# Layer norm, linear attention and a quantised FFN in one program: q and h kept by groups of 512 tokens, Wd narrowed in 64 transfers, more buffers, crossed products a unit later

**Profile.** The page is one execution under the profiler, slowest core; times in us unless marked ns, Lnnn a source line. Parts: engine busy times, 40 slices in busy tenths (PEclk is TensorE's granted clock), DMA queues, the critical chain, the costliest instruction groups (busy, mean ns, idle before and its releaser), DMA issues.

```text
span 2766.1 us, 36813 instructions; the slowest of 8 cores (2722.3 to 2766.1 us)
## 1 busy us (share of the span) xinstructions
PE 2559.3 (93%) x11940; PEld 1181.7 (43%) x12176; DVE 1476.7 (53%) x2157; ACT 638.3 (23%) x848; POOL 522.7 (19%) x504
## 2 busy tenths in 40 slices
PE   4989889999889889988889899999899999999999
PEld 3544333444444334433334344444344444444444
DVE  4558676665656656676775455653545222222332
ACT  3432222233442423322323233331000000000000
POOL 4545433313220000232330000000323000000000
PEclk8999999999999999999999999999999999999999
DMA  8715333479885865755566543337997545564432
GB/s 205 166 40 102 69 67 68 79 116 190 167 162 82 131 120 112 152 111 133 115 130 100 103 87 67 61 61 188 254 284 218 212 172 173 146 195 167 166 89 69
DMA packets 238074, 368.50 MB, mean 133 GB/s; under 512 B 139200, under 2 KB 149568, under 8 KB 228672
## 3 DMA queue, kind: packets, MB, share of 16 engines
q0 software_dynamic: 32112, 153.14, 29.9%
q1 hardware_dynamic: 205776, 213.00, 27.6%
HBM read 409.10 MB, written 98.57 MB: 184 GB/s over the span
## 4 chain that ended last, share of the span: by engine, by line
PE 74%; DMA 10%; DVE 9%; issue 5%; ACT 1%; POOL 1%; DVEq 0%; SPq 0%; ACTq 0%; POOLq 0%
PE ps L1426 43%; PE ps L1529 22%; PE ps L1518 6%; DMA h_scr<-hst 4%; PE ps L1393 2%; DMA x_h<-x 2%; DMA x_t<-x 1%; DVE hst L1034 1%; DMA s_scr<-xs 1%; DVE wA L903 1%; DVE sumB L876 1%; DVE m L973 1%; DMA q_scr<-qst 1%; DVE e L843 1%; DMA wB<-wu 1%
## 5 line engine op out<-in xcount | busy, mean ns | idle before, releaser
L1529 PE MATMUL ps<-wdB,hT 128*128 128x512 bf16 x2760 | 605.0, 379 | 3.0
L1426 PE MATMUL ps<-xT,wS 128*128 128x512 bf16 x2007 | 480.4, 379 | 12.6 <-ACT m4s L1266 9.7
L1529 PEld LDWEIGHTS ps<-wdB,hT 128*128 128x128 bf16 x2816 | 275.5, 98 | 332.2
L1426 PE MATMUL ps<-xT,wA 128*128 128x512 bf16 x1001 | 263.2, 407 | 93.2 <-DVE m L973 91.5
L1426 PEld LDWEIGHTS ps<-xT,wS 128*128 128x128 bf16 x2048 | 200.0, 98 | 255.2 <-issue 16.4
L1426 PE MATMUL ps<-xT,wB 128*128 128x512 bf16 x1004 | 241.7, 381 | 8.7 <-DVE pst L853 7.6
L1426 PE MATMUL ps<-sumB,wA 128*128 128x512 bf16 x1005 | 246.3, 386 | 1.0
L1141 DVE TENSOR_TENSOR fst<-ps,sdB 128x512 f32<-128x512 f32 x64 | 44.3, 692 | 374.8 <-PE ps L1529 374.8
L1426 PE MATMUL ps<-sumB,wS 128*128 128x512 bf16 x1001 | 240.7, 381 | 1.4 <-issue 0.2
L1426 PE MATMUL ps<-sumB,wB 128*128 128x512 bf16 x1002 | 239.9, 379 | 1.2
L1518 PE MATMUL ps<-woB,qT 128*128 128x512 bf16 x1003 | 222.9, 382 | 16.1 <-DVE woB L961 15.0
(11 more groups left out here) (106 smaller groups left out, 2594.9 us busy)
## 6 DMA issues: line engine op xcount, KB each, us to landing
wdB<-wd_scr POOLq DMA_DIRECT2D x24, 1408.0 KB, 12.7
wA<-wg POOLq DMA_DIRECT2D x49, 512.0 KB, 6.2
wB<-wu POOLq DMA_DIRECT2D x49, 512.0 KB, 8.9
h_scr<-hst SPq DMA_DIRECT2D x176, 128.0 KB, 6.4
wd_scr<-wd POOLq DMA_DIRECT2D x16, 1408.0 KB, 16.1
hT<-h_scr SPq DMA_DIRECT2D x16, 1408.0 KB, 8.3
x_t<-x SPq DMA_DIRECT2D x16, 1024.0 KB, 10.2
x_h<-x SPq DMA_DIRECT2D x32, 512.0 KB, 10.3
```

The source lines that it names most:

```text
L1426: ins = e.matmul(ps[bank], a[:, k, :], b[:, k, :], start=(first and k == 0), stop=(last and k == 7), skip_group_check=not (first and last))
L1529: ins = e.matmul(ps[O_BANKS[t % 8]], hT[il][:, k, :], wdB[SLOT_OF[n]][:, k, :], start=(k == 0), stop=(k == NHT - 1))
```

**Timings so far.**

- median of 3 runs: 2768.54 us (2767.05 to 2772.42)
- profiled execution's own time: 2767.69 us
- its span on the slowest core, core 6: 2766.1 us (the eight cores 2722.3 to 2766.1)
- busy: PE, DVE, ACT, POOL: 2559.3, 1476.7, 638.3, 522.7 us
- mean granted clock of TensorE on core 6: 0.973
- VectorE waiting for stores of h: 33.7 us in 6 places
- stores of h (176 of 128 KB), from issue to landing: median 6.4, longest 36.2 us
- narrowing of Wd (16 of 1408 KB), begun: from 772.8 to 1600.7 us

**Computes.**

```python
xn = layernorm(x)
Xn = layernorm(xn) * gamma + beta
Q, K, V = split(Xn @ W_in + b_in)            # 2048 -> 3 * 2048
K, V = rotary(K), rotary(V)                  # first 1024 columns, in pairs
A = 0.5 * sum_tokens(K/|K| * V/|V|) + 0.5    # one number a column
s = (A * Q) @ W_out + b_out + xn
W = lambda wq, sc: (wq - 128) * sc[:, None]  # weights come as int32
h = silu(xn @ W(wq_gate).T) * (xn @ W(wq_up).T)   # 2048 -> 5632
g = silu(h @ W(wq_down).T)                   # 5632 -> 2048
out = x + s * g
```

**Modification.** q and h are kept in DRAM and in the SBUF by groups of 512 tokens instead of 128, so a row of a store is 1,024 bytes long instead of 256, and the loads back are fewer and larger. x has six load buffers instead of three, hst has eight instead of four. Wd is narrowed in 64 transfers of 8 rows, one a unit from the twentieth gate/up unit on, instead of 16 transfers, one in every fourth unit from the third on. The crossed products of a K/V unit are computed inside the next unit, behind its L973 and its L979. The first unit waits for one plain product less before it starts. ScalarE begins the stores of h, a unit later, instead of SyncE. Loads of Wd and of h for the last stage are begun later in the output projection. The first stage's statistics are also ordered a little differently, and qst lies elsewhere. The core of the diff:

```diff
+NXT = 6
+NARROW_AT = GB + 20
...
-    at, s = {QB + 7: (0, 1, 2)}, 3
+    at, s = {QB + 5: (0, 1, 2)}, 3
...
-    q_scr = nc.dram_tensor("q_scr", [NT, 128, NKT, 128], BF16, kind="Internal").ap()
+    q_scr = nc.dram_tensor("q_scr", [4, 128, NKT, 512], BF16, kind="Internal").ap()
...
-    h_scr = nc.dram_tensor("h_scr", [NT, 128, NHT, 128], BF16, kind="Internal").ap()
+    h_scr = nc.dram_tensor("h_scr", [4, 128, NHT, 512], BF16, kind="Internal").ap()
...
-    RA = at(88, 24)
-    x_t = [RA.al(f"x_t{i}", [128, D], F32) for i in range(3)]
+    x_t = [at((88, 96, 104, 32, 40, 48)[i], 8).al(f"x_t{i}", [128, D], F32) for i in range(NXT)]
...
-    qst = [at(186 + i, 1).al(f"qst{i}", [128, 512], BF16) for i in range(4)]
+    qst = [at(166 + i, 1).al(f"qst{i}", [128, 512], BF16) for i in range(4)]
...
-    hst = [at(186 + i, 1).al(f"hst{i}", [128, 512], BF16) for i in range(4)]
+    hst = [at((186, 187, 188, 189, 166, 167, 168, 169)[i], 1).al(f"hst{i}", [128, 512], BF16) for i in range(8)]
...
-    qT = at(0, 64).al("qT", [128, NT, NKT, 128], BF16)
+    qT = at(0, 64).al("qT", [128, 4, NKT, 512], BF16)
...
-    RA = at(108, 44)
-    hT = [RA.al(f"hT{i}", [128, NHT, 128], BF16) for i in range(4)]
-    RA = at(0, 44)
-    hT += [RA.al(f"hT{i}", [128, NHT, 128], BF16) for i in range(4, 8)]
+    hT = [at((108, 0)[i], 44).al(f"hT{i}", [128, NHT, 512], BF16) for i in range(2)]
...
+        def store_cross(i):
+            _, m, p = UNITS[i]
+            for half in range(2):
+                n = 2 * p + half
+                e.wait_ge(v_x, cross_at(i) + half + 1)
+                store_pst(PST_AT[i] + 2 + half, c_scr[(m - 8) // 2, :, n * 512:(n + 1) * 512])
+
         def store_kv(i):
             _, m, p = UNITS[i]
-            q = PST_AT[i]
+            if i >= 1 and rot_odd(i - 1):
+                store_cross(i - 1)
             for half in range(2):
                 n = 2 * p + half
                 e.wait_ge(v_p, NPL + 2 * i + half + 1)
-                store_pst(q, p_scr[m, :, n * 512:(n + 1) * 512])
-                q += 1
-                if rot_odd(i):
-                    e.wait_ge(v_x, cross_at(i) + half + 1)
-                    store_pst(q, c_scr[(m - 8) // 2, :, n * 512:(n + 1) * 512])
-                    q += 1
+                store_pst(PST_AT[i] + half, p_scr[m, :, n * 512:(n + 1) * 512])
...
-                e.dma_start(q_scr[4 * n:4 * n + 4, :, m, :].rearrange("t p c -> p t c"),
-                            qst[c].rearrange("p (t c) -> p t c", t=4)).then_inc(d_qs[c], 16)
-
-        def store_h(i):
-            _, m, p = UNITS[i]
-            for half in range(2):
-                c, n = 2 * (i - GB) + half, 2 * p + half
-                e.wait_ge(v_h, c + 1)
-                e.dma_start(h_scr[4 * n:4 * n + 4, :, m, :].rearrange("t p c -> p t c"),
-                            hst[c % 4].rearrange("p (t c) -> p t c", t=4)).then_inc(d_hs[c % 4], 16)
+                e.dma_start(q_scr[n, :, m, :], qst[c]).then_inc(d_qs[c], 16)
...
-                for il in range(14):
-                    load_q(il)
+                for n in range(3):
+                    load_q(n)
...
+        load_q(3)
+        for b in range(8):
+            e.wait_ge(d_hs[b], 16 * NGU // 4)
+
+        def load_hT(g, hh):
+            for s in range(4):
+                e.dma_start(hT[g][:, s * SEG:(s + 1) * SEG, :],
+                            h_scr[2 * hh + g, :, s * SEG:(s + 1) * SEG, :]).then_inc(d_hT[g], 16)
...
-            if t in (20, 24, 28, 32):
-                load_hT((t - 20) // 4, 0)
+            if t == 36:
+                load_hT(0, 0)
...
-            if t in (51, 54, 57, 59):
-                e.wait_ge(t_y, t + 1)
-                load_hT((51, 54, 57, 59).index(t) + 4, 0)
+            if t == 60:
+                e.wait_ge(t_y, 60)
+                load_hT(1, 0)
...
-            if 24 <= t < 32:
+            if t in (27, 31):
                 e.wait_ge(t_d, t + 1)
-                load_hT(il, 1)
+                load_hT((27, 31).index(t), 1)
...
-            seg = slice(k % 4 * SEG, (k % 4 + 1) * SEG)
-            e.dma_start(wd_scr[k // 4, :, seg, :], wd4[k // 4, :, seg, :]).then_inc(d_wn, 16)
+            rows = slice(k % 16 * 8, (k % 16 + 1) * 8)
+            e.dma_start(wd_scr[k // 16, rows], wd4[k // 16, rows]).then_inc(d_wn, 16)
...
-            if i >= GB and (i - GB) % 4 == 2 and (i - GB) // 4 < 16:
-                narrow_wd((i - GB) // 4)
+            if NARROW_AT <= i < NARROW_AT + 64:
+                narrow_wd(i - NARROW_AT)
...
+            if part == 3:
+                for b in (4, 5, 6, 7):
+                    e.wait_ge(d_hs[b], 16 * NGU // 4)
             load_wo_part(1, part)
-        e.wait_ge(d_wn, 16 * 16)
+        e.wait_ge(d_wn, 16 * 64)
...
-            if t in (10, 12, 14, 28):
-                load_wd(0, (10, 12, 14, 28).index(t))
+            if t in (40, 42, 44, 46):
+                load_wd(0, (t - 40) // 2)
...
+        def crossed(i, half):
+
+            _, m, _ = UNITS[i]
+            e.wait_ge(a_e, copies_to(i) - 1 + half)
+            if half == 0:
+                cross(PST_AT[i] + 2, ps[i % 2], bvP[:, m:m + 1], c11[0], c11[1], e21)
+            else:
+                cross(PST_AT[i] + 3, ps[2 + i % 2], bkP[:, m:m + 1], c22[0], c22[1], e12)
...
+            if i >= 1 and rot_odd(i - 1):
+                crossed(i - 1, 0)
             extra(i, 1)
...
             e.tensor_tensor(m145, m45, ps[4], ALU.add).then_inc(v_m145, 1)
+            if i >= 1 and rot_odd(i - 1):
+                crossed(i - 1, 1)
...
-                q = PST_AT[i]
                 e.wait_ge(v_c11, i + 1)
-                product_a(q, i)
-                if rot_odd(i):
-                    e.wait_ge(a_e, copies_to(i) - 1)
-                    cross(q + 1, ps[i % 2], bvP[:, m:m + 1], c11[0], c11[1], e21)
+                product_a(PST_AT[i], i)
                 e.wait_ge(v_c22, i + 1)
-                product_b(q + (2 if rot_odd(i) else 1), i)
-                if rot_odd(i):
-                    e.wait_ge(a_e, copies_to(i))
-                    cross(q + 3, ps[2 + i % 2], bkP[:, m:m + 1], c22[0], c22[1], e12)
+                product_b(PST_AT[i] + 1, i)
...
-                    if c >= 4:
-                        e.wait_ge(d_hs[c % 4], 16 * (c // 4))
-                    e.scalar_tensor_tensor(hst[c % 4], (ps[i % 2], c22[0])[half], suP[:, m:m + 1],
+                    if c >= 8:
+                        e.wait_ge(d_hs[c % 8], 16 * (c // 8))
+                    e.scalar_tensor_tensor(hst[c % 8], (ps[i % 2], c22[0])[half], suP[:, m:m + 1],
                                            (c11[0], sig2)[half], ALU.mult, ALU.mult).then_inc(v_h, 1)
...
+        def store_h(i):
+            _, m, p = UNITS[i]
+            for half in range(2):
+                c, n = 2 * (i - GB) + half, 2 * p + half
+                e.wait_ge(v_h, c + 1)
+                e.dma_start(h_scr[n, :, m, :], hst[c % 8]).then_inc(d_hs[c % 8], 16)
...
+                if k >= 1:
+                    store_h(i - 1)
...
-                if j == 0:
-                    e.wait_ge(d_q[il], 16)
+                if j == 0 and il % 4 == 0:
+                    e.wait_ge(d_q[il // 4], 16)
...
-            if q in (0, 4):
-                e.wait_ge(d_hT[il], 16 * (1 + q // 4))
+            if q in (0, 4) and il % 4 == 0:
+                e.wait_ge(d_hT[il // 4], 64 * (1 + q // 4))
```

More of the change, by code:

```diff
@@ L313, in build_program @@
     d_cst, d_id = sem("d_cst"), sem("d_id")
-    d_x = [sem(f"d_x{i}") for i in range(3)]
+    d_x = [sem(f"d_x{i}") for i in range(NXT)]
     d_w = [sem(f"d_w{i}") for i in range(NSLOT)]
@@ L320, in build_program @@
     d_rc, d_rs = sem("d_rc"), sem("d_rs")
-    d_q = [sem(f"d_q{i}") for i in range(NT)]
+    d_q = [sem(f"d_q{i}") for i in range(4)]
     d_wo = [[sem(f"d_wo{i}_{q}") for q in range(4)] for i in range(2)]
@@ L325, in build_program @@
     d_ss = [sem(f"d_ss{i}") for i in range(4)]
-    d_hs = [sem(f"d_hs{i}") for i in range(4)]
+    d_hs = [sem(f"d_hs{i}") for i in range(8)]
     d_wd = [[sem(f"d_wd{i}_{s}") for s in range(4)] for i in range(2)]
@@ L331, in build_program @@
     d_o = [sem(f"d_o{i}") for i in range(3)]
-    d_hT = [sem(f"d_hT{i}") for i in range(8)]
+    d_hT = [sem("d_hT0"), sem("d_hT1")]
     v_eps, v_bn, v_mv, v_cst = sem("v_eps"), sem("v_bn"), sem("v_mv"), sem("v_cst")
@@ L416, in load_x @@
         def load_x(il):
[L417 to L420, removed]
+            if il >= NXT:
+                e.wait_ge(v_mv, il - NXT + 1)
+                e.wait_ge(g_x2, il - NXT + 1)
+            e.dma_start(x_t[il % NXT], x_in[il * 128:(il + 1) * 128, :]).then_inc(d_x[il % NXT], 16)
         def store_pst(q, dst):
@@ L495, in prog_sync @@
         e.dma_start(cst, cst_in).then_inc(d_cst, 16)
-        for il in range(2, 10):
+        for il in range(2, 12):
             load_x(il)
@@ L499, in prog_sync @@
             store_plain(u)
-            for il in {1: (10,), 2: (11, 12), 5: (13, 14), 6: (15,)}.get(u, ()):
```

(61 more changed lines are left out.)

**Predicted.** It took TensorE, busy 93% of the span, to set the time, with its stops and the lower clock after them. Terms: -36 - 3 - 15 - 8 - 3 + 6 = -59 us, from 2768.5 to 2710 us, between 2675 and 2750.

**Outcome.** Faster: a run takes 2.4% less time than it did.

The changed kernel took 2698.1, 2702.1 and 2703.3 us; the ratio to the kernel before is 0.9759, 95% interval 0.9735 to 0.9783, so 67 us of 2767.8 us went away. (In two further executions one die ran at a lower clock and they took 2975 and 3074 us; ratios here leave such executions out.) The profiled execution spans 2700.6 us on its slowest core, core 0.

The account below looks back on a forecast made before the run.

Parts of the forecast that it names:

- the step that moves the crossed products: K/V units: crossed products no longer stand ahead of the next unit's L973; should give 15 us.
- three stalls on stores of h: Gate/up: three stalls of 12 us, where VectorE waits for a late store of h, taken as gone, 36 us.
- nothing changes: Middle of gate/up, where VectorE runs beside GpSimd: waits for L973 there stay as they were; no gain or loss.
- strongest way to the other side: Gate/up: 64 narrowing transfers cost 1 us a unit, late hT loads 10 us; 2784 us; chance of slower 0.05.
- shorter waits on woB: Output stage: the 15.0 us wait for scaled woB shrinks by 8, as xs no longer stand behind late h stores.
- bunched loads: Late output stage: hT and Wd loads begun close together cost 6 us.
- a shorter wait on the last plain product: First stage: the first unit waits less for L853, the last plain K/V product; 3 us gained of 7.6.
- more x buffers: First 50 us: DMA share is already 0.95, so more x buffers bring little, 3 us.

**Why the prediction was right, and which of its steps were not.**

In this part the 128 units are numbered from 1: 1 to 24 are K and V (the crossed products belong to every second one from 9 on), 25 to 40 Q, 41 to 128 gate and up. A stretch runs from VectorE's first operation of one unit to that of another. TensorE's fifth product of the unit waits for this operation.

**The total.** The forecast was 2710 us, between 2675 and 2750; the kernel took 2698 to 2703 us. Its sum of -59 us stood against a measured -65.5 us between the slowest cores (-50.6 between the medians of the eight). The sign and the size were right, but not all of the terms: the main one was too small by half, the one for the stores of h had the right size while a gain and a loss beside it were missed, and one small one had the wrong sign. That the total came so close is partly luck: the misses cancelled.

**The main cause: crossed products later.** The forecast gave 15 us to the step that moves the crossed products of a unit behind the next unit's first VectorE operation. This was mis-sized; it gives 34, more than half of the whole gain. With these products alone moved in the old kernel, the sixteen K/V units that have them fell from 232 to 198.6 us on every core; with them alone moved back in the new kernel, the stretch was 233.0 us again. I had taken a share of the waits of TensorE for VectorE, which in this stretch are 22.3 us in all. The two traces show what that leaves out. Units 9 to 25 on the slowest core before, and on that after (TensorE's busy time and matmuls come first, the clock is the third number from the end):

```profile
296.60:529.30 232.70, 206.57 (x890) 90.71 (x906) 156.61 (x217) 63.00 (x96) 90.09 (x80) 0.95 0.33 65
```

```profile
287.90:486.30 198.40, 193.10 (x880) 87.39 (x897) 149.91 (x211) 61.35 (x96) 92.95 (x80) 1.00 0.37 74
```

TensorE stood 26.1 us before and 5.3 after, which is 21 of the 34 us. The other 13.5 are its own busy time: the matmuls of the same units (a few records are missing) took 206.6 us at a granted clock of 0.95 and 193.1 at 1.00. So the price of a stop was the stop and the lower clock that came with it. The chain of work that ended last shows a stop in the old kernel (crA, e and the pst of L845 are the crossed products of both halves, L973 is the next unit's first operation):

```profile
317.28 0.74 DVE pst L830
318.02 0.67 DVE crA L842
...
318.79 1.63 DVE e L843
...
320.93 0.70 DVE pst L845
...
322.53 0.75 DVE crA L842
...
323.38 0.70 DVE e L843
...
324.24 0.70 DVE pst L845
...
325.25 0.70 DVE m L973
325.94 0.14 issue
326.08 7.89 PE ps L1426 x28
```

In the chain of this stretch the crossed products are 17% before (40 us) and 8% after (16 us). After the move VectorE does part of that work where it waited for ScalarE before. From unit 1 to Q on the slowest core these waits were before and after:

```profile
DVE part L995 <- ACT sqb L1192: 30.3, 13, 3.6
DVE part L995 <- ACT e L1283: 23.4, 8, 4.3
```

```profile
DVE part L1004 <- ACT sqb L1197: 22.0, 12, 3.4
DVE part L1004 <- ACT e L1295: 10.5, 5, 2.3
```

**Gate/up.** The forecast took three stalls on stores of h as gone, 12 us each, 36 us in all, and credited pieces of 1,024 bytes, eight buffers and the moved narrowing together. Three such stalls were there on the slowest core, and each was worth about what was said: besides the stores of 36.2 and 35.0 us its chain has a third, and the stretches of the second and the third (units 53 to 69, 93 to 128) fell by 11.9 and 9.7 us. But that the whole stage gained 36.8 us (26.2 in units 41 to 53, 11.9 in 53 to 69, 9.7 in 93 to 128, less 11.0 in 69 to 93) is luck in part. Half of the 26.2 us was another stall, which the forecast didn't have, and it paid for a loss that the forecast didn't have either. This stall is on the chain of all eight old cores as a load of x of 20 to 25 us, which seven follow with an up weight; on the slowest:

```profile
774.58 21.08 DMA x_h<-x
797.52 17.29 DMA wB<-wu
...
1496.87 33.35 DMA h_scr<-hst
```

Cores 0, 2 and 4, which waited only 2 to 3 us for stores of h in all, took 168 to 171 us for units 41 to 53, and the changed kernel 157.0: 11 to 14 us were the loads' alone. The others took 178 to 183. In the medians the whole stage gained 17.5 us and not 36.8, since most cores had fewer stalls.

Behind both kinds stood the narrowing of Wd. GpSimd's large transfers before (timeline: start, duration of the issue, what):

```profile
772.79 0.54 POOL L629 DMA_DIRECT2D wd_scr<-wd  x1
...
891.79 0.54 POOL L629 DMA_DIRECT2D wd_scr<-wd  x1
...
951.17 0.54 POOL L629 DMA_DIRECT2D wd_scr<-wd  x1
...
1494.31 0.54 POOL L629 DMA_DIRECT2D wd_scr<-wd  x1
```

The slow load of x was begun 1.8 us behind the first, the stores of h that took 36.2, 35.0 and 33.4 us were begun 0.7, 2.3 and 2.6 us behind the others; the median of such stores was 6.4 us. Behind the last, four loads of the output weights were begun as well. With nothing but the narrowing moved and cut small in the old kernel, units 41 to 53 took 155.7 us instead of 179.4, with stores of 256 bytes; one store of 38.3 us was still left on one core. The other remedy works for the stores too, and not for the loads: with the narrowing put back as it was in the new kernel, no core waited for a store of h, and units 41 to 53 took 168.3 us, stopped by weight loads of up to 29 us. Which of longer pieces, eight buffers and ScalarE's queue protects the stores wasn't separated; the pieces aren't needed, since with h back in 256 bytes in the new kernel (and the narrowing late) no core waited either.

The Trainium skill says in "DMA: Bandwidth & Descriptors", "Queues, rings and completion order", that each DMA engine takes turns between the queues it has work for, a packet at a time; the traces agree in so far as a store on SyncE's queue took 36.2 us beside a narrowing on GpSimd's. The same page ("Specifications") wants pieces of at least 512 bytes for line rate. No run here shows it: the median from issue to landing was 2.6 us with 256 bytes and 2.9 with 1,024, both begun by ScalarE. The short pieces cost 8 us in units 93 to 128 (431.4 us against 423.0), but only where ScalarE began them; in the old kernel with the narrowing moved, SyncE began them and seven cores took 423 to 424 us.

**The middle of gate/up, where the forecast said "nothing changes".** This was wrong. Units 69 to 93, beside the rotated token sums, grew from 339.4 to 348.5 us, and the narrowing is the cause: put back as it was, they took 339.6; moved alone in the old kernel, 349.0. The forecast's strongest way to the other side, that one small transfer a unit delays the units by 1 us each on all 64, came in a small form: 9 us on these 24 units, and nothing that shows in the others; the 64 transfers run from unit 61 to 124. Whether the size of the transfers or their place does it wasn't separated. In the new kernel this loss, and 3 us of the output stage, all but equal the 11 us that the moved narrowing saves in units 41 to 53.

**The output stage.** The forecast had -8 us for shorter waits on woB, the scaled output weights, and +6 for bunched loads; the stretch from unit 128 to the first matmul of the down projection came out 13 us longer, and the wait on woB grew from 15.0 to 24.5 us. The second term was too small and ate the first. The transfers begun between tiles 36 and 46 (5.8 MB of h, 5.8 MB of Wd) held a store of s, and with it the next x, VectorE and the scaled woB. The chain of the changed kernel, where the median of such stores is 3.3 us:

```profile
1976.99 27.59 DMA s_scr<-xs
2004.74 0.78 POOL xs L772
...
2008.33 0.68 DVE woB L966 x2
```

With the same layout and the loads begun at the old tiles the stretch took 242.3 us instead of 259.7 (246.4 before), and the wait on woB 10.4 us: the grouping by 512 tokens costs nothing there, the time of the loads does.

**The first stage.** Two terms of -3 us each, for a shorter wait on the last plain product and for more x buffers: 5.9 us came on the slowest core. The wait of 7.6 us for that product is gone, while one of 7.2 us for a V weight of the plain products is new. The two terms weren't separated by a run.

**What to carry to other kernels.**

Before a small transfer is blamed for being slow, look at what was begun just ahead of it on the other queues: here moving the large one freed the weight loads and nearly all of the stores, while shaping and buffering the stores freed the stores alone. Then price where the large one goes: in the changed kernel its new place took back almost all that it gave. Where extra work of one engine stands ahead of the operation that releases the next unit, the waits that the profile books under that operation are too low a price, since the clock that falls with each stop comes on top (21 and 13.5 us here). Large loads for the next stage are a cost of the stage in which they run; here spreading them over its tiles took 17 us off it.

**What the runs showed of the hardware.**

On some cores TensorE's granted clock sat at 0.81 from about 100 to 225 us, between its two levels of 2.4 and 1.2 GHz, though TensorE didn't stop. Cores 7 and 4 of the new kernel with the crossed products in their own unit ran the same program (stretch, length, busy time of TensorE with its matmuls, and so on; 0.79 and 1.00 are the clocks):

```profile
100.00:125.00 25.00, 25.00 (x130) 12.08 (x129) 11.10 (x26) 10.52 (x26) 12.59 (x10) 0.79 0.56 94
```

```profile
100.00:125.00 25.00, 25.00 (x159) 13.08 (x158) 13.56 (x31) 12.34 (x29) 16.67 (x12) 1.00 0.58 104
```

Both were busy all the time, 130 matmuls against 159. Core 7 reached unit 1 at 194.0 us and unit 9 116.1 us later, core 4 at 180.2 and 106.6 us later: 23 us together. It ended by itself: from 250 to 300 us all cores were at 0.93 to 0.97. It came on six of the eight cores there, on all eight with the loads spread, on two each with h in 256 bytes and with the narrowing as before, and on none in the profiled executions of the kernel before or of the changed kernel. These four kernels ran on one chip, on which the old kernel took 2750 to 2758 us, no more than elsewhere, and the two with one part alone on another. No kernel with the old first stage had it in its profile; what calls it up stays open. The Trainium skill, "TensorE: Matmul & The Clock Gate", Part 1 under "Seeing it yourself", describes a current limit that holds a whole die at 13/16 of the clock, 0.8125.
The issue of one store of 128 KB could hold ScalarE's sequencer for 6.58 us, and of another 9.67 us, with pieces of 256 bytes, where 0.47 us was the median; with pieces of 1,024 bytes the longest was 3.6 us and the median 0.34.
